# A selective-scan block: C products joined in pairs, the gate and TensorE's row reordered, and the softplus sum moved from VectorE to GpSimd

**Trace summary.** One profiled execution on the slowest core, in us unless ns is written; L12 is line 12 of the kernel. 1 busy time (PEld: TensorE's weight loads), 2 busy tenths in 40 slices (PEclk: granted clock), 3 DMA queues, 4 the chain that ended last, 5 costly groups with the idle time before them and its releaser, 6 DMA issues.

```text
span 3517.1 us, 63452 instructions
## 1 busy us (share of the span) xinstructions
PE 2977.8 (85%) x19444; PEld 1912.8 (54%) x19444; DVE 3356.7 (95%) x2589; ACT 2913.9 (83%) x6446; POOL 3304.7 (94%) x1667
## 2 busy tenths in 40 slices
PE   8688888888888888888888888888888888888877
PEld 4355555555555555555555555555555555555544
DVE  0899999999999999999999999999999999999998
ACT  4788888888888888888888888888888888878775
POOL 0899999999999999999999999999999999999997
PEclk9889999999999998999999999999999999999888
DMA  8655565555565556555556556556556555555532
GB/s 250 202 166 167 175 187 159 178 172 174 173 178 170 175 167 181 169 175 176 172 167 183 165 175 181 164 168 180 170 172 181 173 167 174 177 155 173 158 118 72
DMA packets 279756, 601.45 MB, mean 171 GB/s; under 512 B 29089, under 2 KB 96033, under 8 KB 279426
## 3 DMA queue, kind: packets, MB, share of 16 engines
q1 hardware_dynamic: 279426, 597.34, 56.7%
HBM read 477.96 MB, written 119.28 MB: 170 GB/s over the span
## 4 chain that ended last, share of the span: by engine, by line
POOL 42%; issue 38%; DVE 13%; PE 2%; ACT 2%; POOLq 1%; DMA 1%; SPq 0%; DVEq 0%; ACTq 0%
POOL h L1192 27%; POOL dbu L1201 7%; DVE h L1062 5%; POOL dtx L1217 4%; POOL dbu_third L1210 4%; DVE ps_dbu L1043 3%; DVE h L1093 2%; DVE h L1081 2%; ACT dec L844 1%; POOLq L250 1%; DVE h L1078 1%; PE ps_zo L571 0%; DMA xsh<-xs_rows 0%; DMA xs_rows<-xs 0%; POOL dtx L1226 0%
## 5 line engine op out<-in xcount | busy, mean ns | idle before, releaser
L1192 POOL TENSOR_TENSOR h<-h,c_bc 128x1024 f32<-128x1024 f32 x1022 | 2402.7, 2360 | 93.0 <-DVE h L1062 77.9
L844 ACT ACTIVATE dec<-rep,a_neg 128x256 f32<-128x256 f32 x2816 | 1193.1, 495 | 213.7 <-DVE h L1062 210.6
L1062 DVE TENSOR_TENSOR_SCAN h<-dec,ps_dbu 128x1024 f32<-128x1024 f32 x512 | 1169.3, 2284 | 14.6 <-ACT dec L844 1.3
L559 PE MATMUL ps_sum<-h,fold 128*32 128x256 f32 x8192 | 687.3, 409 | 482.4 <-POOL h L1192 477.8
L1043 DVE TENSOR_TENSOR ps_dbu<-rep,ps_b 128x1024 f32<-128x1024 f32 (+1 forms) x768 | 875.0, 1139 | 26.5
L873 ACT ACTIVATE ps_dbu<-rep,a_neg 128x256 f32<-128x256 f32 x1024 | 446.1, 468 | 241.4 <-DVE h L1081 209.5
L559 PEld LDWEIGHTS ps_sum<-h,fold 128*32 128x32 f32 x8192 | 164.9, 110 | 867.7 <-POOL h L1192 747.4
L539 PE MATMUL ps_zo<-xz,w_in 128*128 128x256 f32 x2048 | 634.6, 464 | 1.7 <-issue 1.5
L1201 POOL TENSOR_TENSOR dbu<-rep,b_bc 128x1024 f32<-128x1024 f32 x256 | 604.6, 2362 | 0.0
L1093 DVE TENSOR_TENSOR_SCAN h<-ps_dbu,dbu 128x512 f32<-128x512 f32 x512 | 593.6, 1201 | 3.4 <-ACT ps_dbu L873 2.9
L539 PEld LDWEIGHTS ps_zo<-xz,w_in 128*128 128x128 f32 x2048 | 453.4, 233 | 185.8 <-issue 114.7
(11 more groups left out here) (130 smaller groups left out, 2618.1 us busy)
## 6 DMA issues: line engine op xcount, KB each, us to landing
rep<-dtx_rows SPq DMA_DIRECT2D x512, 512.0 KB, 4.6
dtx_rows<-dtx SPq DMA_DIRECT2D x256, 256.0 KB, 4.9
xs_rows<-xs SPq DMA_DIRECT2D x128, 262.0 KB, 2.3
xsh<-xs_rows SPq DMA_DIRECT2D x128, 262.0 KB, 3.5
xsh<-xs_rows SPq DMA_DIRECT2D x128, 261.5 KB, 4.3
xsh<-xs_rows SPq DMA_DIRECT2D x128, 261.0 KB, 5.1
xsh<-xs_rows SPq DMA_DIRECT2D x128, 260.5 KB, 5.8
x_ln<-x SPq DMA_DIRECT2D x32, 512.0 KB, 6.7
```

Of the source, the lines that this page charges most:

```text
L559: last = nc.tensor.matmul(ps_y[j * CB:(j + 1) * CB, a * T:(a + 1) * T], fold[:, :], h[:, i % NH, j, :], start=False, stop=(n == QN - 1))
L844: last = nc.scalar.activation(dec[:, n, j, :], rep[:, k, 0, j, :], ACT.Exp, scale=a_neg[:, 2 * m + k, j, n:n + 1])
L1062: v.tensor_tensor_scan(h[:, n, :, :].rearrange("p c t -> p (c t)"), dec[:, n, :, :].rearrange("p c t -> p (c t)"), ps_dbu[:, :], 0.0, ALU. ...
L1192: nc.gpsimd.tensor_tensor(hb, hb, c_bc[:, par, n, :][:, None, :].to_broadcast([P, NB, T]), ALU.mult).then_inc(s_hc, 1)
```

**Starting point.**

| what | value |
|---|---|
| time, median of 3 | 3519.07 us (3517.42 to 3520.11) |
| the profiled execution | 3518.98 us, span 3517.1 us |
| VectorE (DVE) busy | 3356.7 us, 95% |
| GpSimd (POOL) busy | 3304.7 us, 94% |
| TensorE (PE) busy | 2977.8 us, 85% |
| ScalarE (ACT) busy | 2913.9 us, 83% |
| GpSimd's C products (L1192) | 1022 of 2360 ns, 2402.7 us |

**Reference program.**

```python
xz = einsum('bsd,ed->bse', xn, in_proj_w); x_in, z = split(xz, 2)
u = silu(causal_conv(x_in) + conv_b)
dt_r, B, C = split(einsum('bsd,ed->bse', u, x_proj_w), [64, 80])
dt = softplus(einsum('bsr,dr->bsd', dt_r, dt_proj_w) + dt_proj_b)
A = -exp(A_log)
def step(h, inp):
    h = h * exp(dt_t[:, :, None] * A) + (dt_t * u_t)[:, :, None] * B_t[:, None, :]
    return h, einsum('bdn,bn->bd', h, C_t)
y = (ys + u * D_param) * silu(z)
out = x + gate[:, None, :] * einsum('bsd,ed->bse', y, out_proj_w)
```

**Modification.** A C product now covers two units at once (four instructions of 128x2048 a step instead of eight of 128x1024), and TensorE takes the sums in pairs, in a new row. ScalarE writes max(x, 0) into `dtx` before it takes the absolute value; GpSimd adds the two parts of softplus, which VectorE did before. The third input term of each odd chunk, half of which GpSimd made, is made whole by VectorE, and its decays whole by ScalarE into `dec`. VectorE's gate stands behind the third input term. Waits for `s_dt` that guarded the bank of x become waits for `s_abs`.

```diff
...
                     pe.wait_ge(s_mod, 2)
                 need(pe, s_xsh[m % 2], 16 * TAPS * (NP // 2 * g + m // 2 + 1))
                 need(pe, s_u, 2 * M)
-                need(pe, s_dt, min(M - 3, 2) if isinstance(M, int) and M < NP + 3 else all_of(M - 4, NP * G))
+                need(pe, s_abs, min(M - 3, 2) if isinstance(M, int) and M < NP + 3 else all_of(M - 4, NP * G))
                 for a in (0, 1):
                     for q in range(Q):
                         last = nc.tensor.matmul(
...
                 if m == 0:
                     need(pe, s_xd, g + 1)
                 need(pe, s_u, 2 * (M + 4) if isinstance(M, int) and M < 2 else all_of(2 * (M + 5), NC * G))
-                need(pe, s_dt, M)
+                need(pe, s_abs, M)
                 for a in (0, 1):
                     last = nc.tensor.matmul(ps_dt[:, a * T:(a + 1) * T], w_dt[:, (2 * m + a) * P:(2 * m + a + 1) * P],
                                             xdbl[:, par, :], start=True, stop=True)
...
                     need(pe, s_xs, NP * G)
                     need(pe, s_xd, G)
                 if m == 1:
-                    need(pe, s_dt, NP * G)
+                    need(pe, s_abs, NP * G)
                 if m >= 2:
                     need(pe, s_dbu, ND * NC * G)
                 for c in range(NC - 2):
...
 
             def step(g, par, m):
                 item(g, par, m, 0, in_proj_z, 0)
-                item(g, par, m, 0, skip, 0)
-                item(g, par, m, 0, sum_states, 0)
                 item(g, par, m, 0, in_proj_z, 1)
-                item(g, par, m, 0, sum_states, 1)
+                for i in (6, 7):
+                    item(g, par, m, -1, sum_states, i)
                 if not opens(g, m):
                     item(g, par, m, 6, convolve)
                 item(g, par, m, 7, in_proj_x, 0)
-                item(g, par, m, 0, sum_states, 2)
                 item(g, par, m, 7, in_proj_x, 1)
+                item(g, par, m, 0, skip, 0)
+                for i in (0, 1):
+                    item(g, par, m, 0, sum_states, i)
                 if opens(g, m):
                     convolve(1, 1, 1)
                     convolve(1, 1, 2)
                 item(g, par, m, 2, dt_proj)
                 if exists(g - 1):
                     out_proj(g - 1, 1 - par, m)
-                item(g, par, m, 0, sum_states, 3)
+                for i in (2, 3):
+                    item(g, par, m, 0, sum_states, i)
                 item(g, par, m, 0, skip, 1)
-                if closes(g, m):
-                    last_out_begun(0)
-                item(g, par, m, 0, sum_states, 4)
-                if closes(g, m):
-                    last_out_begun(1)
-                if m == 3 and exists(g + 1):
-                    spread_b(g + 1, 1 - par, 0)
-                item(g, par, m, 0, sum_states, 5)
                 if exists(g - 1):
                     rows_of_out(g - 1, 1 - par, m)
                 if m == 0 and exists(g + 2):
                     transposes(g + 2, 0)
-                if closes(g, m):
-                    last_out_begun(2)
                 if m == 1 and exists(g + 1):
                     x_proj(g + 1, 1 - par, 0)
-                item(g, par, m, 0, sum_states, 6)
-                if m == 1 and exists(g + 1):
                     x_proj(g + 1, 1 - par, 1)
                 if m == 3 and exists(g + 1):
+                    spread_b(g + 1, 1 - par, 0)
                     spread_b(g + 1, 1 - par, 1)
                 if closes(g, m):
-                    last_out_begun(3)
-                item(g, par, m, 0, sum_states, 7)
+                    for piece in range(NP):
+                        last_out_begun(piece)
+                for i in (4, 5):
+                    item(g, par, m, 0, sum_states, i)
                 if m == 0 and exists(g + 2):
                     transposes(g + 2, 1)
 
...
                 dt_proj(0, 0, 1)
 
             def drain():
+                for i in (6, 7):
+                    sum_states(G - 1, 1, NP - 1, i)
                 for m in range(NP):
                     last_out_ended(m)
                 for m in range(NP):
...
 
                 M = NP * g + m
                 need(act, s_dtp, M + 1)
+                need(act, s_dts, 32 * M)
+                nc.scalar.activation(dtx[:, 0, :], ps_dt, ACT.Relu)
                 need(act, s_dt, M)
                 nc.scalar.activation(sp[:, :], ps_dt, ACT.Abs).then_inc(s_abs, 1)
                 need(act, s_abs, M + 1)
...
                 if n == 0:
                     need(act, s_rep_dt[k], 16 * (NP * g + m + 1))
                 need(act, s_scan, QN * (s - 1) + n + 1)
-                for j in range(NB // 2 if k == 1 and n == QN - 2 else NB):
+                for j in range(NB):
                     last = nc.scalar.activation(dec[:, n, j, :], rep[:, k, 0, j, :], ACT.Exp,
                                                 scale=a_neg[:, 2 * m + k, j, n:n + 1])
                 last.then_inc(s_dec, 1)
-
-            def third_decays(g, par, m):
-
-                s = NC * g + 2 * m + 1
-                need(act, s_scan, QN * s + QN - 2)
-                for j in range(NB // 2, NB):
-                    last = nc.scalar.activation(ps_dbu[:, j * T:(j + 1) * T], rep[:, 1, 0, j, :], ACT.Exp,
-                                                scale=a_neg[:, 2 * m + 1, j, QN - 2:QN - 1])
-                last.then_inc(s_dec_third, 1)
 
             def apply_gate(g, m):
                 need(act, s_oc, NP * g + m + 1)
...
                 item(g, par, m, 7, conv_input)
                 item(g, par, m, 2, softplus)
                 item(g, par, m, 1, decays, 0, 0)
-                item(g, par, m, 0, third_decays)
                 if exists(g - 1):
                     apply_gate(g - 1, m)
                 item(g, par, m, 0, last_decays, 1)
...
                 conv_input(1, 1, 3)
                 softplus(0, 0, 2)
                 decays(0, 0, 1, 0, 0)
-                third_decays(0, 0, 0)
                 last_decays(0, 0, 0, 1)
                 rstd_of(2)
                 normalize(2)
...
         def _(dve):
             v = nc.vector
 
-            def make_dt(g, par, m):
-                M = NP * g + m
-                need(dve, s_dts, 32 * M)
-                need(dve, s_l, M + 1)
-                v.scalar_tensor_tensor(out=dtx[:, 0, :], in0=ps_dt, scalar=0.0, in1=sp[:, :],
-                                       op0=ALU.max, op1=ALU.add).then_inc(s_dt, 1)
-
             def input_terms(g, par, m, k, n):
                 s = NC * g + 2 * m + k
                 if isinstance(s, int):
...
                     need(dve, s_bgen, 2 * g + n // HN + 1)
                 if not isinstance(s, int):
                     need(dve, s_scan, QN * s + n)
-                nb = NB // 2 if k == 1 and n == QN - 2 else NB
-                v.tensor_tensor(ps_dbu[:, 0:nb * T].rearrange("p (c t) -> p c t", c=nb),
-                                rep[:, k, 1, 0:nb, :],
-                                ps_b[:, n * T:(n + 1) * T][:, None, :].to_broadcast([P, nb, T]),
+                v.tensor_tensor(ps_dbu[:, :].rearrange("p (c t) -> p c t", c=NB), rep[:, k, 1, :, :],
+                                ps_b[:, n * T:(n + 1) * T][:, None, :].to_broadcast([P, NB, T]),
                                 ALU.mult).then_inc(s_dbu, 1)
 
             def scan_waits(s, n):
...
                     scan_waits(s, n)
                 states = h[:, n, js, :].rearrange("p c t -> p (c t)")
                 in_bank = ps_dbu[:, half * 2 * T:(half + 1) * 2 * T]
-                if k == 1 and half == 1:
-                    need(dve, s_dbu_third, NP * g + m + 1)
-                    need(dve, s_dec_third, NP * g + m + 1)
-                    v.tensor_tensor_scan(states, in_bank, dbu_third[:, :, :].rearrange("p c t -> p (c t)"), 0.0,
-                                         ALU.mult, ALU.add).then_inc(s_scan, 1)
-                else:
-                    v.tensor_tensor_scan(states, dec[:, n, js, :].rearrange("p c t -> p (c t)"), in_bank, 0.0,
-                                         ALU.mult, ALU.add).then_inc((s_scan_half, s_scan)[half], 1)
+                v.tensor_tensor_scan(states, dec[:, n, js, :].rearrange("p c t -> p (c t)"), in_bank, 0.0,
+                                     ALU.mult, ALU.add).then_inc((s_scan_half, s_scan)[half], 1)
 
             def scan_last(g, par, m, k, half):
 
...
                     item(g, par, m, 0, input_terms, k, 0)
                     item(g, par, m, 0, scan_unit, k, 0)
                     item(g, par, m, 0, input_terms, k, 1)
+                    item(g, par, m, 0, scan_unit, k, 1)
+                    item(g, par, m, 0, input_terms, k, 2)
                     if k == 0:
                         item(g, par, m, -1, gate_y)
-                    item(g, par, m, 0, scan_unit, k, 1)
-                    item(g, par, m, 0, input_terms, k, 2)
-                    if k == 1 and not opens(g, m):
-                        item(g, par, m, 2, make_dt)
```

(50 more changed lines are left out.)

**After the run.** New time over old: 1.0563, so slower.

The changed kernel takes 3715.78 us (median; 3714.24 to 3718.35), 1.0563 times the 3518.24 us of the kernel before (95% interval 1.0546 to 1.058): 197.5 us slower.

The account below looks back on a forecast made before the run. The prediction took VectorE to bound the kernel. It put 8 us on VectorE's trade, 22 us on TensorE's row and 4 us on the last step; as not every group need pay fully, 3545 us was likeliest, range 3520 to 3568.

Parts of the forecast that it names:

- VectorE's trade: On VectorE, two instructions of 0.60 us each give way to one of 1.26 us: 8 us over 128 steps.
- GpSimd lies off the path: The joined C products save GpSimd a few tenths of a microsecond, which by itself buys the kernel nothing.
- What TensorE's row costs: Once in each of 32 groups, sums of units 4 and 5 wait behind the x projection: 22 us in all.
- ScalarE keeps its place: ScalarE's extra max(x, 0), about 0.5 us, barely fits its idle 0.37 to 1.02 us before the last decays.
- The end: In the last step, four output pieces stand ahead of the last sums on TensorE: some 4 us more.

**Why the prediction was wrong.**

**The main cause.** The change costs 197.5 us because VectorE, which sets the pace, now waits 205.6 us for TensorE's sums of states, against 10.5 us before; its own work grew by only 6.3 us. The sums are late because they stand in TensorE's new row behind matmuls that wait for ScalarE and then mostly run at a lower clock, in two places of nearly equal weight.

- Once a group, the sums of units 6 and 7 stand behind transposes of the input that wait for ScalarE's modulation, and behind z: 92.0 us at VectorE's gate, where it multiplies the summed states by silu of z. In one such group TensorE stood 4.40 us ahead of the transposes, and z then took 5.69 us at 0.63 of the full clock, where it takes 3.72 us at 1.00; VectorE waited 2.84 us. With the new row and the gate's new place alone put into the kernel before, it took 3619.27 us, 100.6 us slower, with 90.2 us at the gate and only 16.6 us at the scan of a chunk's third unit.
- In most steps the sums of units 2 and 3 stand behind the dt and the output projection, and the dt projection waits for silu of u, 226.4 us in all: 98.4 us at the third scan. All 93 waits there fall in steps in which the granted clock dropped. In 95 of the 122 steps that make both projections it was 0.87 or less over the two, which took 6.21 us on average; in the other 27 it was 1.00, they took 4.58 us, and the scan never waited, though TensorE had stood as long for silu ahead of them (1.83 us on average, and 1.88 us in the 95). This part needs the third decays too. Made whole, they hold up ScalarE's silu by two instructions, about 0.8 us. With the second transposes moved behind z and half of these decays made late again the kernel took 3569.95 us; with the transposes moved alone it took 3685.97 us, and the third scan's wait was 44.4 us in place of 162.4 us.

The two places overlap, so their shares are not a plain sum: moving the transposes alone took the gate's wait from 92.0 to 7.3 us, but the third scan's rose from 98.4 to 162.4 us and the time fell by only 30 us.

**VectorE's trade.** The prediction said that two instructions of 0.60 us each give way to one that holds the engine 1.26 us, some 8 us over 128 steps. This step held: VectorE's busy time rose by 6.3 us.

**GpSimd lies off the path.** Held. Its busy time fell from 3304.7 to 3231.1 us and brought nothing; with single products on the new row the kernel took 3718.12 us, as long as with joined ones.

**What TensorE's row costs.** This is the step that failed. The time went the way that was forecast, but not for the place that was named. The prediction looked for sums with new matmuls ahead of them in one place only, behind the x projection, and put 22 us there. The waits that this place belongs to, those of first and second scans, measured 15.2 us, which is near; but with the row and the gate's place alone in the kernel before, where the x projection stands in the same place, they measured 3.5 us, and why was not tried. The sums of units 2 and 3 and of units 6 and 7, which have other neighbours in the new row as well, were not followed, and they cost 98.4 and 92.0 us. The waits for the row came to 205.6 us where 22 us stood. The forecast also took TensorE's matmuls at the lengths that they had before, and in most steps the dt and the output projection ran 1.6 us longer than at full clock. A small misreading changes little: the 1.75 us taken for the second half of the x projection are of seven of its eight matmuls, and all eight took 1.97 us, some 7 us more over the groups.

**ScalarE keeps its place.** The prediction compared ScalarE's added 0.5 us with its idle time ahead of the last decays, found that it fits, and stopped there. The last decays were indeed hardly late: VectorE waits 3.5 us for them in all. But ScalarE also releases TensorE, by silu of u in the middle of the step, and what moved ahead of silu was not softplus but half of the third decays, about 0.8 us. That release, which TensorE's dt projection waits for, was not looked at.

**The end.** The prediction added 4 us for output pieces ahead of the last sums. No such loss shows: the last wait at the gate is 7.3 us, and was 7.9 us.

**Why no simple swap repairs it.** With the sums of units 2 and 3 put ahead of the output projection, the kernel took 3821.93 us: the third scan's wait went, and one of 171.3 us for the last decays came. ScalarE makes those decays behind the output's gate, and that gate waited 2.00 us for the late projection in one step of this run. The Trainium skill, TensorE: Matmul & The Clock Gate, section "Architectural detail: the array is 16× 32×32, not 1× 128×128", calls ScalarE and VectorE strictly first in, first out, and says that TensorE can pull weight loads ahead of matmuls in flight. The changed kernel's trace agrees: sums whose states were ready at 1746.42 ran at 1750.47, behind the output projection.

**What stays open.** With the transposes moved and half of the third decays late again the kernel is still 51 us slower than before, and VectorE still waits 44.4 us at the third scan. In that kernel too each of these waits falls in a step with a lowered clock, and in one of them TensorE had stood 2.36 us for GpSimd's joined product; single products were not tried in that kernel. Whether the whole third decays cost anything on the old row, where the dt projection came later, was not tried.

**What to carry to other kernels.**

When an in-order row is reordered, list for every item that another engine waits for what now stands ahead of it, and what each of those waits for itself; here the matmuls that waited also ran slower behind their wait. An engine with idle time ahead of its own deadline can still be late for another engine in the middle of the step, so check each of its releases and not only the last. And where one wait is taken away and the time hardly falls, look for the wait that it had hidden.

**What the runs showed of the hardware.**

Some of TensorE's waits cost more than their length, since the granted clock had fallen when its work went on. With the sums of units 2 and 3 ahead of the output projection and the second transposes behind z, TensorE stood still 2.85 us of the time ahead of 1742.34, and the stretches behind it show (columns: stretch, its length, busy us and instructions of TensorE, weight loads, VectorE, ScalarE and GpSimd, then granted clock, DMA share, GB/s):

```profile
1742.30:1744.50 2.20, 2.08 (x4) 1.17 (x4) 2.17 (x2) 2.17 (x3) 2.20 (x2) 0.50 0.30 123
1744.50:1746.40 1.90, 1.87 (x17) 0.60 (x17) 1.87 (x2) 1.84 (x5) 1.90 (x1) 0.50 0.37 141
1746.40:1748.60 2.20, 2.20 (x10) 1.88 (x7) 2.13 (x3) 2.18 (x5) 1.86 (x2) 0.61 0.23 41
1748.60:1751.00 2.40, 2.40 (x13) 2.09 (x11) 2.02 (x2) 0.00 (x0) 2.40 (x1) 1.00 1.01 242
```

At 0.50, the lower level of 1.2 GHz, the dt projection took 2.08 us, where the kernel before had 1.03 us at a clock of 1.00; the two sums took 1.94 us and not 1.07. The Trainium skill, TensorE: Matmul & The Clock Gate, section "HAM oscillation — how this bites in real kernels", tells of a matmul kernel that waits for DMA in every turn of its loop and starts each next turn at the lower clock. These stretches agree, with a wait for ScalarE in place of DMA; in the changed kernel a wait of 1.87 us was followed by a clock of 1.00, so not every wait here does it.

What the lower clock costs in the changed kernel can be estimated from its rows. In each of the 91 steps that make both projections and in which the third scan waits, its wait is shorter than what the two projections took over 4.58 us, so at full clock nearly all of the 98.4 us would be gone. At the gate the same sum, z over 3.72 us, comes to some 57 us of the 92.0 us. No run held the clock fixed, and what made TensorE stand still is the order of its row and the third decays, so this is no second cause beside them but the way in which they cost so much.

Joining two C products into one instruction saved little: 4528 ns against twice 2360 ns.
